# A message-passing layer on one core: running sums and extremes of a tile move from PE and SBUF to DVE and PSUM

## The chip, the cores and the metric

The kernel runs on one core of one Trainium2 chip. Its time is the device time of one execution in microseconds. Engines are named as in the profile: PE (TensorE, with PEld its weight loads), DVE (VectorE), ACT (ScalarE), POOL (GpSimd) and SP (SyncE, which only starts DMAs here). The kernel before was run three times besides the profiled execution.

## What is computed

There are N = 3125 nodes with D = 128 features and 53,125 directed arcs (src, dst), one of each node to itself among them. Three layers follow each other, each in this way:

```
msg  = concat(h[src], h[dst]) @ Mw.T + Mb
s1, s2, mx, mn = segment sum of msg, of msg*msg, segment max, min over dst
var  = relu(s2/deg - (s1/deg)^2);  std = sqrt(var + 1e-30)
agg  = concat(mx, mn, std, var)
u    = concat(h, agg, agg*amp(deg), agg*att(deg)) @ Uw.T + Ub
h    = leaky_relu(batch_norm(u) @ mix_w.T + mix_b) + h
h    = elu(layer_norm(h))
```

In the reference's layer the self loops are added a second time (loops are appended to the given arcs), and after the third layer the input is added and normed once more. The part of the message that depends on h[dst] is the same for all arcs of a node; what is left to gather is one row p = h @ Mw_src + Mb per arc, and the row of its squares.

## The kernel before

**Tiles and groups.** Nodes are sorted by their number of arcs and cut into T = 25 tiles of 128. A tile t gathers PLAN[t] rows per node: 8 for the first tile, 23 for the last but one, 27 for the last, 406 over all. Slots beyond a node's own arcs hold its own row again. Rows are gathered in groups of up to GW = 4 (the list GROUPS, L92 to L104, 111 groups); a tile's first group always has 4, its second the odd rest if there is one, and the last tile ends with a single row. They land in the buffer G, a ring of R = 16 groups. A gathered row has 256 elements in layers 1 and 2: p, which is compared, and its squares, so that both can be summed. In layer 0 a 257th element holds the rank of the source node.

**Three layers, two stages each.** Stage A gathers and aggregates and makes the update u; stage B norms, mixes and makes the next rows p, which are stored to HBM (p_by_rank) before the next layer's gathers can begin.

**Stage A by engine.** Each engine has a program of its own, in order; they meet in semaphores, and the loop variable n counts groups.

- POOL (`gather`, L532 to L550) issues one indirect DMA per row of 128 nodes. From group 16 on it waits until DVE has compared, and PE has summed, group n - 15 (and in layer 0 until ACT has copied the ranks out).
- PE (`sums`, L664 to L691) adds the rows to a tile's sums in PSUM: a matmul of the identity with the base rows (L674), then one per gathered row (L689). One matmul in fp32 shows as two in the trace. It then does, for the finished tile: four transposes of the aggregates (`turn`, L699) one group after the tile's end, the update products (`update`, L709 and L712) two groups after it, and the transpose of the update (`turn_update`, L719) four groups after it. PSUM banks 0 and 1 hold the sums, 2 and 3 the turned aggregates, 4 and 5 the products, each by t % 2.
- ACT squares the mean from the sums in PSUM (`square_mean`, L846), makes the deviation (L850) and copies the turned aggregates (`copy_turned`, L857) one group later, the first part of the product (`copy_product`, L863) two and the turned update (`copy_update`, L869) four groups after the tile's end.
- DVE (`compare`, L1128 to L1163) keeps maxima and minima in acc in SBUF, four rows side by side: a tile's first comparison takes its first and its first full later group (L1140), an odd rest group is added (L1147), then each full group takes two operations of 512 elements (L1162, L1163). `close` (L1229) folds the four columns with four operations, `extremes` (L1239) takes in the tile's own row. `variance` (L1251) comes one group after the tile's end, `combine` (L1258), which makes the update out of three products, four, and `statistics` (L1265) six.

Nodes with too many arcs for tile 24 borrow room in tile 0: their partial sums and extremes are moved by PE (L678 to L686) at the start of tile 24.

The signal of PE that a tile's chain waits for is set by the last instruction of each of these steps: `pe_used` (sums of a group), `agg_turned`, `z_done` (update products), `u_turned`. The order in each engine's stage A is:

```
DVE:  statistics(n-6), combine(n-4), variance(n-1), compare(n), close, extremes
ACT:  copy_update(n-4), copy_product(n-2), deviation(n-1), copy_turned(n-1), square_mean(n)
PE:   sums(n), turn_update(n-4), update(n-2), turn(n-1)
```

## Time and profile before

| | us |
|---|---|
| median of three runs | 2193.98 |
| lowest and highest | 2188.68, 2201.49 |
| profiled execution, its own time | 2176.93 |
| its span, first to last instruction | 2175.1 |
| PE busy in the span | 1220.4 |
| DVE, ACT, POOL busy | 710.2, 313.6, 1289.9 |
| mean granted TensorE clock | 0.772 of full speed |

Busy time is what an engine's instructions took. The idle time in front of a group of instructions is given with what ended it: another engine's instruction, a DMA, "issue" (nothing that the profile shows) or "remote" (a signal whose source the profile did not find). Times in a timeline count from the start of the span.

### The profile page before, as it was taken

The page shows a single profiled execution, that of the slowest core. Times are in us where ns is not written, and L with a number is a line of the kernel's source. Part 1 is how long each engine was busy: PE and PEld are TensorE (multiplying, and loading weights), DVE is VectorE, ACT ScalarE, POOL GpSimd, SP SyncE. Part 2 cuts the span into 40 slices and gives each one's busy share as a digit, 9 for nine tenths or more (in the row PEclk, how much of TensorE's full clock was granted, in tenths as well). Part 3 has the DMA queues.
Part 4 walks back from the last instruction along what each step waited for, and adds up shares of the span by engine and source line. Part 5 has one row for each costly group of instructions (what it writes and reads, how often), then busy time and mean ns, then how long its engine had stood idle before and what let it go on. Part 6 is the DMA issues. An engine that isn't in the chain of part 4 may idle for free.

```text
span 2175.1 us, 14665 instructions
## 1 busy us (share of the span) xinstructions
PE 1220.4 (56%) x4692; PEld 874.1 (40%) x4692; DVE 710.2 (33%) x1711; ACT 313.6 (14%) x807; POOL 1289.9 (59%) x1344
## 2 busy tenths in 40 slices
PE   5330665565555682275475753784156566654585
PEld 5220444454444541154353542552144344443452
DVE  8700322332223351023232321353033233322344
ACT  0110410110000153010010000035010000000015
POOL 2756476677666407666666767505756666766604
PEclk9855787787777796587787876897588778777798
DMA  6253233333333213233333333203322333333200
GB/s 61 60 154 94 59 97 87 86 92 94 90 90 91 63 66 110 83 94 87 93 88 88 94 90 94 78 29 117 104 78 84 94 91 87 95 89 95 85 15 30
DMA packets 88488, 183.62 MB, mean 84 GB/s; under 512 B 31790, under 2 KB 47489, under 8 KB 88409
## 3 DMA queue, kind: packets, MB, share of 16 engines
q0 software_dynamic: 61264, 164.22, 26.8%
q1 hardware_dynamic: 27150, 18.51, 3.8%
q8 instruction: 35, 0.57, 0.1%
q14 instruction: 39, 0.32, 0.0%
HBM read 169.06 MB, written 14.98 MB: 85 GB/s over the span
## 4 chain that ended last, share of the span: by engine, by line
another core or an unknown queue 44%; PE 30%; issue 14%; ACT 6%; DVE 4%; POOL 1%; DMA 1%; SPq 0%; DVEq 0%; POOLq 0%
PE ps L689 13%; PE ps L712 8%; PE ps L709 1%; PE ps L699 1%; ACT base L830 1%; POOL out_h L560 1%; PE ps L719 1%; PE ps L674 1%; ACT msq L846 1%; PE ps L739 1%; PE ps L639 1%; PE ps L754 1%; ACT u_sb L863 1%; ACT agg L850 1%
## 5 line engine op out<-in xcount | busy, mean ns | idle before, releaser
L548 POOL DMA_INDIRECT G<-p_by_rank,index x812 | 796.0, 980 | 532.3 <-issue 229.4
L689 PE MATMUL ps<-G,wide_ident 128*128 128x256 f32 x2436 | 636.7, 412 | 17.3 <-DMA G<-p_by_rank,index 17.3
L689 PEld LDWEIGHTS ps<-G,wide_ident 128*128 128x128 f32 x2436 | 501.2, 210 | 116.4 <-DMA G<-p_by_rank,index 20.7
L548 POOL DMA_INDIRECT G<-p_by_node,index x406 | 402.8, 992 | 219.0 <-issue 119.8
L712 PE MATMUL ps<-w_u_sb,aggT 128*128 128x384 f32 x600 | 272.9, 610 | 310.4 <-issue 231.4
L1261 DVE SCALAR_TENSOR_TENSOR u_sb<-ps,amp,u_sb 128x128 f32<-128x128 f32 x75 | 26.3, 351 | 941.3 <-ACT u_sb L863 647.3
L712 PEld LDWEIGHTS ps<-w_u_sb,aggT 128*128 128x128 f32 x600 | 141.4, 242 | 441.6 <-issue 305.0
L699 PE MATMUL ps<-wide_ident,agg 128*128 128x128 f32 x300 | 61.2, 339 | 234.7 <-ACT agg L850 128.9
L699 PEld LDWEIGHTS ps<-wide_ident,agg 128*128 128x128 f32 x300 | 42.1, 171 | 257.9 <-ACT agg L850 139.2
L719 PE MATMUL ps<-wide_ident,u_sb 128*128 128x128 f32 x75 | 23.9, 318 | 195.2 <-DVE u_sb L1263 116.3
L857 ACT ACTIVATE aggT<-ps 128x512 f32<-128x512 f32 x75 | 44.8, 597 | 463.6 <-remote 357.4
L1140 DVE TENSOR_TENSOR acc<-G 128x512 f32<-128x512 f32 x150 | 96.3, 683 | 40.8 <-DMA G<-p_by_rank,index 39.6
L863 ACT ACTIVATE u_sb<-ps 128x128 f32<-128x128 f32 x75 | 20.8, 278 | 571.0 <-remote 340.3
L719 PEld LDWEIGHTS ps<-wide_ident,u_sb 128*128 128x128 f32 x75 | 11.1, 148 | 207.0 <-DVE u_sb L1263 123.4
L1253 DVE SCALAR_TENSOR_TENSOR var<-ps,rdeg,msq 128x128 f32<-128x128 f32 x75 | 26.1, 349 | 198.6 <-ACT msq L846 101.4
L1162 DVE TENSOR_TENSOR acc<-acc,G 128x512 f32<-128x512 f32 x126 | 86.4, 686 | 5.2 <-issue 0.2
L1163 DVE TENSOR_TENSOR acc<-acc,G 128x512 f32<-128x512 f32 x126 | 86.4, 685 | 0.0
L709 PE MATMUL ps<-w_own,hT 128*128 128x384 f32 x150 | 76.2, 596 | 0.0
L869 ACT ACTIVATE uT<-ps,v_sb 128x128 f32<-128x128 f32 x75 | 27.6, 367 | 332.5 <-remote 201.7
L560 POOL DMA_INDIRECT out_h<-G,index x25 | 25.1, 1004 | 69.0 <-ACT G L924 62.6
L639 PE MATMUL ps<-w_p_sb,hT 128*128 128x128 f32 x150 | 24.1, 307 | 60.8 <-issue 54.5
L1233 DVE TENSOR_TENSOR acc<-acc 128x256 f32<-128x256 f32 x150 | 57.2, 423 | 2.6
(202 smaller groups left out, 1108.2 us busy)
## 6 DMA issues: line engine op xcount, KB each, us to landing
G<-p_by_rank,index POOLq DMA_INDIRECT x812
G<-p_by_node,index POOLq DMA_INDIRECT x406
p_by_rank<-base SPq DMA_DIRECT2D x12, 512.0 KB, 3.0
p_by_node<-G SPq DMA_DIRECT2D x6, 514.0 KB
w_u_sb<-in_w_u SPq DMA_DIRECT2D x3, 768.0 KB
x_r<-rows_by_rank SPq DMA_DIRECT2D x1, 1600.0 KB
windows<-src_pad SPq DMA_DIRECT2D x1, 1118.0 KB, 22.6
index<-rows_by_rank SPq DMA_DIRECT2D x1, 468.0 KB
```

The costliest lines, as they stand in the source:

```text
L548: g.indirect_dma_start(G[:, n % R, j, 0:w], None, table, bass.IndirectOffsetOnAxis(ap=index[:, t, k0 + j:k0 + j + 1], axis=0))\
L560: g.indirect_dma_start(out, bass.IndirectOffsetOnAxis(ap=index[:, t, NODE:NODE + 1], axis=0), o_sb[:, (t // 4) % 2, (t % 4) * D:(t % 4 + 1 ...
L639: ins = mm(ps[:, 4 + c % 2, i * D:(i + 1) * D], hT[:, hot(t0 + i)], w_p_sb[:, :], start=True, stop=True)
L689: ins = mm(out_ps, ident[:, :], G[:, n % R, k, 0:2 * D], start=False, stop=n in END and k == nk - 1)
L699: ins = nc.tensor.transpose(ps[:, 2 + t % 2, i * D:(i + 1) * D], agg[:, t % 2, i * D:(i + 1) * D], ident[:, :])
L709: mm(z, hT[:, hot(t)], w_own[:, :], start=True, stop=False)
L712: ins = mm(z, aggT[:, t % 2, i * D:(i + 1) * D], w_u_sb[:, i, :], start=False, stop=i == 3)
L719: nc.tensor.transpose(ps[:, 7, 0:D], u_sb[:, t % 2, :], ident[:, :]).then_inc(u_turned.sem, 1)
L1140: ins = TT(acc[:, i, :, :], first, here, op)
L1162: TT(acc[:, 0, :, :], acc[:, 0, :, :], here, ALU.max)
L1163: TT(acc[:, 1, :, :], acc[:, 1, :, :], here, ALU.min).then_inc(dve_used.sem, 1)
L1233: ch.step(TT(acc[:, i, 0:2, :], acc[:, i, 0:2, :], acc[:, i, 2:4, :], op))
```

## The change

The sums move from PE to DVE, and the running values of a tile from SBUF to PSUM: `run` (sums of p and of its squares, four rows side by side, banks 0 and 1), `top` (bank 6) and `low` (bank 3). ACT copies a tile's first group there (`begin`). DVE adds and compares each later group with three operations (`accumulate`), takes in the node's own row after the second group (`own_rows`), and closes the tile with three reductions into `tot` and `agg` in SBUF. PE keeps `turn`, `update` and `turn_update`, with one PSUM bank each for the turned aggregates (2) and the product (4) in place of two. The borrowed rows are moved after tile 1 and put into tile 24's base rows after tile 2. POOL no longer waits for PE.

```diff
@@ POOL, gather
                         pool.wait_ge(dve_used.sem, dve_used.at(l, n - R + 1))
-                        pool.wait_ge(pe_used.sem, pe_used.at(l, n - R + 1))
@@ PE
-            def sums(l, n):
...
             def turn(l, t):
                 pe.wait_ge(std_ready.sem, std_ready.at(l, t + 1))
                 pe.wait_ge(low_ready.sem, low_ready.at(l, t + 1))
-                if t >= 2:
-                    pe.wait_ge(agg_copied.sem, agg_copied.at(l, t - 1))
+                if t >= 1:
+                    pe.wait_ge(agg_copied.sem, agg_copied.at(l, t))
@@ PE, stage_a
+                for t in range(T):
+                    if t == 0 and l < L - 1:
                         weight_sums(l)
+                    turn(l, t)
+                    update(l, t)
+                    turn_update(l, t)
+                    if t == 1:
+                        lend(l)
@@ ACT
+            def begin(l, t):
+                n = tile_groups[t][0]
+                act.wait_ge(gathered[n % R].sem, gathered[n % R].at(l, slot_before[n]))
+                if t:
+                    act.wait_ge(low_ready.sem, low_ready.at(l, t))
+                f(run, G[:, n % R, :, 0:2 * D], ACT.Copy)
+                f(top, G[:, n % R, :, 0:D], ACT.Copy)
+                f(low, G[:, n % R, :, 0:D], ACT.Copy).then_inc(begun.sem, 1)
@@ ACT, stage_a
+                for n in range(NG + 3):
                     if l == 0 and n < NG:
                         keep_ranks(l, n)
+                    if n < NG and GROUPS[n][1] == 0:
+                        begin(l, GROUPS[n][0])
+                    if n - 1 in END:
+                        copy_product(l, END[n - 1])
+                    if n - 3 in END:
+                        copy_update(l, END[n - 3])
                     if n in END:
                         square_mean(l, END[n])
+                        deviation(l, END[n])
+                        copy_turned(l, END[n])
@@ DVE
+            def accumulate(l, n):
+                t, j, _, nk = GROUPS[n]
+                if j == 0:
+                    return
                 dve.wait_ge(gathered[n % R].sem, gathered[n % R].at(l, slot_before[n]))
...
+                if j == 1:
+                    dve.wait_ge(begun.sem, begun.at(l, t + 1))
+                else:
+                    dve.wait_ge(dve_used.sem, dve_used.at(l, n))
+                here = G[:, n % R, 0:nk, 0:D]
+                TT(run[:, 0:nk, :], run[:, 0:nk, :], G[:, n % R, 0:nk, 0:2 * D], ALU.add)
+                TT(top[:, 0:nk, :], top[:, 0:nk, :], here, ALU.max)
+                TT(low[:, 0:nk, :], low[:, 0:nk, :], here, ALU.min).then_inc(dve_used.sem, 2 if j == 1 else 1)
+                if j == 1:
+                    own_rows(l, n)
@@ DVE, close
+                sums = v.tensor_reduce(tot[:, t % 2, :], run.rearrange("p k f -> p f k"), AX.X, ALU.add)
+                sums.then_inc(summed.sem, 1) if whole else ch.step(sums)
+                most = v.tensor_reduce(agg[:, t % 2, 0:D], top.rearrange("p k d -> p d k"), AX.X, ALU.max)
+                ch.step(most)
+                least = v.tensor_reduce(agg[:, t % 2, D:2 * D], low.rearrange("p k d -> p d k"), AX.X, ALU.min)
+                least.then_inc(low_ready.sem, 1) if ends else ch.step(least)
@@ DVE, stage_a
+                for n in range(NG + 3):
...
                     if n < NG:
+                        accumulate(l, n)
                         if n in CLOSE:
                             close(l, n)
                         if n in END:
+                            variance(l, END[n])
+                    if n - 2 in END:
+                        combine(l, END[n - 2])
+                    if n - 3 in END:
+                        statistics(l, END[n - 3])
+                        if END[n - 3] == 2:
+                            borrow(l)
```

## Rows read from the trace of the kernel before

**Rows 1.** The page, part 1: busy us, share of the span, instructions.

```profile
PE 1220.4 (56%) x4692; PEld 874.1 (40%) x4692; DVE 710.2 (33%) x1711; ACT 313.6 (14%) x807; POOL 1289.9 (59%) x1344
```

**Rows 2.** Windows, the three aggregation stages: length, then busy us per engine.

```profile
137.00:785.00 648.00, 362.62 (x1336) 266.86 (x1337) 189.62 (x488) 85.51 (x290) 402.82 (x406) 0.76 0.33 89
...
819.00:1450.00 631.00, 353.18 (x1255) 256.36 (x1255) 181.62 (x460) 67.60 (x165) 397.90 (x406) 0.76 0.30 86
...
1485.00:2115.00 630.00, 351.33 (x1251) 256.10 (x1252) 181.24 (x458) 67.50 (x166) 398.13 (x406) 0.76 0.29 85
```

**Rows 3.** One line's instructions, POOL's gathers of layer 1: duration min/median/max, then idle.

```profile
L548 POOL DMA_INDIRECT G<-p_by_rank,index x406: 943/949/1467, 819.4 to 1405.9; - x136
...
  remote: 64.3, 21
  DVE acc L1163: 6.4, 2
  PE ps L689: 4.9, 12
```

**Rows 4.** Timeline in layer 1: start, busy, instruction, idle before it.

```profile
871.58 0.60 ACT L857 ACTIVATE aggT<-ps 128x512 f32<-128x512 f32 x1 [35.43 <-issue]
...
1227.47 1.09 POOL L548 DMA_INDIRECT G<-p_by_rank,index  x1 [0.30 <-issue]
...
1231.93 0.37 ACT L869 ACTIVATE uT<-ps,v_sb 128x128 f32<-128x128 f32 x1 [8.38 <-remote]
...
1233.11 1.29 DVE L1140 TENSOR_TENSOR acc<-G 128x512 f32<-128x512 f32 x2
...
1233.77 1.46 POOL L548 DMA_INDIRECT G<-p_by_rank,index  x1 [0.30 <-issue]
...
1255.06 1.12 PE L699 MATMUL ps<-wide_ident,agg 128*128 128x128 f32 x4 [6.41 <-issue]
...
1273.71 0.95 POOL L548 DMA_INDIRECT G<-p_by_rank,index  x1 [0.37 <-issue]
...
1278.60 0.60 ACT L857 ACTIVATE aggT<-ps 128x512 f32<-128x512 f32 x1 [23.59 <-remote]
...
1280.07 0.94 POOL L548 DMA_INDIRECT G<-p_by_rank,index  x1 [5.41 <-remote]
```

**Rows 5.** Timeline at the end of layer 1's stage, after POOL's last gather.

```profile
1407.62 0.60 ACT L857 ACTIVATE aggT<-ps 128x512 f32<-128x512 f32 x1 [1.15 <-issue]
...
1436.92 0.28 DVE L1245 TENSOR_TENSOR agg<-acc,base 128x128 f32<-128x128 f32 x1
```

**Rows 6.** Groups by form, layer 1's stage (819 to 1450): busy, mean ns, idle before.

```profile
L548 POOL DMA_INDIRECT G<-p_by_rank,index x406 | 397.9, 980 | 264.6 <-issue 114.0 <-DMA p_by_rank<-base 75.0 <-remote 64.3
L689 PE MATMUL ps<-G,wide_ident 128*128 128x256 f32 x812 | 211.8, 411 | 8.4 <-DMA G<-p_by_rank,index 8.4
...
L1140 DVE TENSOR_TENSOR acc<-G 128x512 f32<-128x512 f32 x50 | 32.1, 683 | 19.8 <-DMA G<-p_by_rank,index 19.8
...
L1233 DVE TENSOR_TENSOR acc<-acc 128x256 f32<-128x256 f32 x50 | 19.1, 423 | 0.9
...
L857 ACT ACTIVATE aggT<-ps 128x512 f32<-128x512 f32 x25 | 14.9, 597 | 167.0 <-remote 114.1 <-issue 40.8 <-PE ps L699 12.1
...
L869 ACT ACTIVATE uT<-ps,v_sb 128x128 f32<-128x128 f32 x25 | 9.2, 367 | 134.3 <-remote 97.1 <-PE ps L719 34.0 <-issue 3.3
...
L1261 DVE SCALAR_TENSOR_TENSOR u_sb<-ps,amp,u_sb 128x128 f32<-128x128 f32 x25 | 8.8, 351 | 310.9 <-ACT u_sb L863 177.1 <-issue 133.9
...
L863 ACT ACTIVATE u_sb<-ps 128x128 f32<-128x128 f32 x25 | 6.9, 278 | 178.8 <-remote 89.5 <-PE ps L712 75.0 <-issue 14.2
```

**Rows 7.** Groups by form, whole span: two DVE reductions, and an input from PSUM.

```profile
L1033 DVE TENSOR_REDUCE small<-base 128x25 f32<-128x1600 f32 x1 | 3.0, 2974 | 0.0
L1154 DVE TENSOR_TENSOR acc<-acc,ps 128x128 f32<-128x128 f32 x6 | 1.5, 284 | 0.1
L1066 DVE TENSOR_REDUCE small<-base 128x6 f32<-128x210 f32 x3 | 1.1, 373 | 0.4 <-DVE base L1064 0.3
```

More of the change, by code:

```diff
@@ L260, in build @@
         ps = ctx.enter_context(nc.psum_tensor("ps", [P, 8, 512], FP32))
+        run = ps[:, 0:2, :].rearrange("p b (k f) -> p (b k) f", f=2 * D)
+        low, top = (ps[:, b, :].rearrange("p (k d) -> p k d", d=D) for b in (3, 6))
         s_const = sem("constants_set")
@@ L296, in build @@
         w_ready = Signal(sem("own_weights_ready"), 1)
+        p_low = Signal(sem("p_bias_lowered"), 1)
         p_shift = Signal(sem("p_weight_sums"), 1)
@@ new lines, in weight_sums, with lend @@
+                pe.wait_ge(w_ready.sem, w_ready.at(l, 1))
+                mm(ps[:, 5, 0:D], ones_d[:, :], w_p_sb[:, :], start=True, stop=True).then_inc(p_shift.sem, 1)
+            def lend(l):
+                if l < L - 1:
+                    pe.wait_ge(p_low.sem, p_low.at(l, 1))
+                pe.wait_ge(lent_sums.sem, lent_sums.at(l, 1))
+                mm(ps[:, 5, 0:2 * D], shift[0:PADS, :], base[0:PADS, 0, S1:S2 + 1, :].rearrange("p a d -> p (a d)"),
+                   start=True, stop=True)
+                pe.wait_ge(lent_extremes.sem, lent_extremes.at(l, 1))
+                for i, own in ((2, TOP), (3, LOW)):
+                    mm(ps[:, 5, i * D:(i + 1) * D], shift[0:PADS, :], base[0:PADS, 0, own, :],
+                       start=True, stop=False)
+                    ins = mm(ps[:, 5, i * D:(i + 1) * D], ident[0:LAST, :], base[0:LAST, T - 1, own, :],
+                             start=False, stop=True)
+                ins.then_inc(lent_moved.sem, 1)
@@ new lines, in accumulate @@
+                if n not in CLOSE and n in END:
+                    sums, most, least = tot[:, t % 2, :], agg[:, t % 2, 0:D], agg[:, t % 2, D:2 * D]
+                    TT(sums, sums, G[:, n % R, 0, 0:2 * D], ALU.add).then_inc(summed.sem, 1)
+                    TT(most, most, G[:, n % R, 0, 0:D], ALU.max).then_inc(dve_used.sem, 1)
+                    TT(least, least, G[:, n % R, 0, 0:D], ALU.min).then_inc(low_ready.sem, 1)
+                    return
+                if j == 1:
+                    dve.wait_ge(begun.sem, begun.at(l, t + 1))
+                else:
+                    dve.wait_ge(dve_used.sem, dve_used.at(l, n))
@@ new lines, in accumulate, with own_rows @@
+                here = G[:, n % R, 0:nk, 0:D]
[4 more added lines that the diff above has]
+                    own_rows(l, n)
+            def own_rows(l, n):
+                t = GROUPS[n][0]
+                if t % 4 == 0:
+                    dve.wait_ge(base_ready.sem, base_ready.at(l, t // 4 + 1))
+                dve.wait_ge(dve_used.sem, dve_used.at(l, n + 1))
+                ch.step(TT(run[:, 0, :], run[:, 0, :], base[:, t, S1:S2 + 1, :].rearrange("p a d -> p (a d)"), ALU.add))
+                if t:
+                    ch.step(TT(top[:, 0, :], top[:, 0, :], base[:, t, TOP, :], ALU.max))
+                    ch.step(TT(low[:, 0, :], low[:, 0, :], base[:, t, LOW, :], ALU.min))
+                ch.wait()
@@ new lines, in borrow @@
+            def borrow(l):
+                dve.wait_ge(base_ready.sem, base_ready.at(l, NC))
+                dve.wait_ge(lent_moved.sem, lent_moved.at(l, 1))
+                rows = base[:, T - 1, S1:S2 + 1, :].rearrange("p a d -> p (a d)")
+                ch.step(TT(rows, rows, ps[:, 5, 0:2 * D], ALU.add))
+                for i, own, op in ((2, TOP, ALU.max), (3, LOW, ALU.min)):
+                    rows = base[:, T - 1, own, :]
+                    ch.step(TT(rows, rows, ps[:, 5, i * D:(i + 1) * D], op))
+                ch.wait()
@@ L1229, in close @@
             def close(l, n):
+                t = GROUPS[n][0]
+                whole, ends = n in END, n in END and t > 0
                 dve.wait_ge(dve_used.sem, dve_used.at(l, n + 1))
-                both = ((0, ALU.max), (1, ALU.min))
-                for i, op in both:
-                    ch.step(TT(acc[:, i, 0:2, :], acc[:, i, 0:2, :], acc[:, i, 2:4, :], op))
-                ch.wait()
-                for i, op in both:
-                    ch.step(TT(acc[:, i, 0, :], acc[:, i, 0, :], acc[:, i, 1, :], op))
@@ new lines, in close, with lend @@
+                if not ends:
+                    ch.wait()
+                if t == 0:
+                    lend(l)
+            def lend(l):
+                most, least = agg[:, 0, 0:D], agg[:, 0, D:2 * D]
+                v.tensor_copy(base[0:PADS, 0, TOP, :], most[0:PADS, :])
+                v.tensor_copy(base[0:PADS, 0, LOW, :], least[0:PADS, :]).then_inc(lent_extremes.sem, 1)
+                dve.wait_ge(lent_extremes.sem, lent_extremes.at(l, 1))
+                TT(most, most, base[:, 0, TOP, :], ALU.max)
+                TT(least, least, base[:, 0, LOW, :], ALU.min).then_inc(low_ready.sem, 1)
```

133 lines of the change are left out of this document (22 added, 111 removed).

## The prediction

> **What bounds the kernel now.** I read the page first. No engine is full: PE is busy 56% of the span, POOL 59%, DVE 33%, ACT 14% [rows 1]. The windows by stage put 1909 of the 2175 us into the three aggregation stages (648, 631 and 630 us); what lies between them is the short stage B [rows 2]. The change touches only those three, so I work on the middle one and multiply by three.
>
> In that stage POOL issues 406 gathers between 819.4 and 1405.9, 587 us [rows 3]. One gather is 0.949 us at the median and the usual gap behind it is 0.30 us [rows 3, 4], so a POOL that never waited would need 406 x 1.249 = 507 us. The rest: gathers are 0.980 us in the mean [rows 6], which makes 406 x 0.031 = 12.6 us; and POOL waits 64.3 + 6.4 + 4.9 = 75.6 us for buffers [rows 3], of which 35 x 0.30 us would be there anyway, so 65.1 us. That closes the account to 2 us. POOL stopped for "remote" 21 times, 3.06 us each.
>
> The timeline shows what a stop is made of, and it is a surprise. PE's four transposes of tile 17 run at 1255.06, but ACT, which waits for nothing but their signal, starts only at 1278.60, after 23.59 us of "remote" [rows 4]. POOL had issued without a break until 1274.66; 3.9 us after it stopped the signal is there, and at 1280.07 POOL gets buffers again. Another: POOL stops at 1228.56, and the copy of the update's turn, 8.38 us late, starts at 1231.93, 3.4 us after it. When POOL has no gathers left, the same copy starts at 1407.62 after 1.15 us of idleness, the transposes themselves [rows 5]. So **PE's signals are late while POOL issues back to back**, and seem to be released when it stops. ACT lost 114.1, 89.5 and 97.1 us of "remote" before its three copies in this stage, and DVE 310.9 us before the update sum [rows 6], twelve us per tile. All other engines follow: work is held up, the ring of 16 groups fills, POOL stops some 3 us, PE's signals get through, the others advance quickly (from the last gather at 1405.9 [rows 3] to the last tile's extremes at 1436.92, 14 groups in 31 us [rows 5]). That these waits pace the stage, and not PE's 353 busy us of 631 [rows 2], is what I build on.
>
> **Removed.** Per layer 812 PE instructions of 411 ns with G (211.8 us) and 50 of the same size for the base rows (20 us), and DVE's compares and closing: 32.1 us for the 50 operations of L1140, so 54 to 58 for the 84 of the same size in L1162 and L1163, 19.1 at L1233, and with the smaller ones about 150 us [rows 6]. None of these ends the stage's waits by itself, so by themselves they are worth nothing except at the tail. PE's signals per tile fall from 7.4 (4.4 groups, turn, product, update's turn) to 3; the one in front of the variance goes, the other three stay, in series.
>
> **Added on DVE.** A pair of 512-element operations takes 1.29 us (1233.11 [rows 4]), so the second costs 0.61; the step per element is (683 - 423)/256 = 1.02 ns [rows 6]. A group of four rows now costs 1.20 + 0.61 + 0.61 = 2.4 us; 306 rows per layer (406 less the 25 first groups) at 512 elements make 160 us, and 85 x 3 x 0.08 us of overhead 20: 180 us. Own rows: 0.42 + 0.29 + 0.29 less overlap, 0.95 us per tile. Closing is three reductions of 1024, 512 and 512 elements. The trace has two rates: 210 elements with unit step in 373 ns, 1600 with a long step in 2974 ns, 1.86 ns each [rows 7]. So 2.4 to 3.9 us per tile; the step is long here, but in PSUM, which no row shows; I take 3.2. With variance, update sum and statistics, five operations of 128 elements at 0.35 us or less (351 ns at L1261 [rows 6]), 0.6, 0.7 and 0.3 us per tile, DVE is at about 180 + 24 + 80 + 15 + 18 + 7 = 325 us of a 587 us stage. It doesn't become the bound, if the PSUM destination is free. No row of before has DVE writing PSUM; reading it costs nothing (284 ns at L1154 [rows 7] against 423 - 128 x 1.02 = 292 from SBUF). Bounds: the same price, or double; I take the same, since the reads show no extra.
> The Trainium skill (Perfetto Trace Analysis, "Optimizing Scalar/DVE Operations") speaks against the change here: a fixed 125 ns for DVE on PSUM against 60 on SBUF. By it the 255 operations would cost 17 us more per layer; the row with a PSUM input does not show it.
>
> **Added on ACT.** 0.60 us for 512 elements and 0.28 for 128 [rows 6] give 0.83 ns per element, so a tile's three copies take 1.02 + 0.60 + 0.60 less overlap, 2.1 us, 52 us per layer on an engine that was busy 68 of 631. But they stand in a bad place: ACT now does square, deviation and the turned copy of tile t, and only then the copies of tile t + 1, and DVE can't accumulate tile t + 1 before them. Before, DVE and PE went on up to four groups behind a late turning signal; now nothing of the next tile moves.
>
> **The slow gathers.** The 12.6 us above 0.949: those I saw lie beside DVE operations with both inputs in SBUF (1.46 us at 1233.77 beside L1140 [rows 4]). The new operations read one input from PSUM. Between 0 and 12.6 us I take the whole.
> The Trainium skill (SBUF, "Who interferes with whom") has the same: DVE with two SBUF inputs contends with GpSimd's reads, with at most one it does not. The row agrees.
>
> **One tile unhindered**, after: close, then 0.37 square, 0.6 variance, 0.4 deviation, 0.9 transposes, 0.6 copy, 2.1 first group = 5.0; accumulate 7.2; own 0.95; close 3.2; update and statistics 1.0: 17.4 us. POOL needs 16.2 x 1.249 = 20.3 us per tile. So without late signals POOL would set the pace. With them, each stop costs more than before: the 3.4 us until the signal, then copy 0.6, first group 2.1 and the first accumulation (1.7 on average) before any buffer is free, 7.8 us; or, where the product or the update's turn was late, 3.4 + 0.3 + 0.7 + 2.4 = 6.8 us. Mean 7.1. The same sum for before is 3.4 + 0.3 + 0.7 + 1.3 = 5.7, while the trace has 3.06, as groups come free in between; I scale by 7.1/5.7, get 3.8 us, and take off the usual gap: 3.5. Number of stops: 21 before; as a whole tile now hangs on its turning signal I take one per tile, 25. So 25 x 3.5 = 88 us, beside the short waits for DVE and PE (11.3 us less 14 gaps, 7): 507 + 88 + 7 + 2 = 604 us for the gathers, +17.
>
> **The tail.** Behind the last gather 14 or 15 groups are left, in both. Before: 31 us. Now tile 23: 2.2 + 1.9 + 1.0 + 4 x 2.4 + 1.0 + 3.2 = 19, 4.6 to the next tile's first group, tile 24 1.3 + 1.0 + 5 x 2.4 + 1.0 + 3.2 + 0.9 + 1.0 = 20.4, together 44 to 45: +14. What follows (1436.92 to 1447.01) stays.
>
> Sum: (17 + 14) x 3 = +93 us. The profiled execution took 2176.93 us (span 2175.1), 17 us under the median of the runs, 2193.98; **2194 + 93 = 2287 us**.
>
> **Rivals.** (A) *Signals are less late.* PE sends 3 signals per tile in place of 7.4, and if each has to be let through by itself, the critical ones no longer queue behind those of the sums. For: the late ones come one by one. Against: at 835 to 911, when there were few, the first copy waited 35.4 us all the same [rows 4]. If half of the 65 us of stops goes and the slow gathers with it, 45 us per layer at an unchanged tail: 2194 - 135 = 2059. The floor is 507 + 20 us and a tail of 12 (25 less): -85 per layer, 1939. (B) *No change*: dearer stops and tail against the 12.6 us and fewer stops, 2194. (C) *PSUM as destination costs double*: 2.4 us more per group, 306/4 x 2.4 = 184 us, DVE at 510 plus ACT and PE in series 5.0 x 25 = 125, together 635, and the stops' 3.4 us x 20: 703, so +116 and a tail of +32: 2194 + 444 = 2638. It decides as soon as a group of four takes over 4 us. (D) *It doesn't do what it says*: not possible, the matmuls with G are gone from the text.
>
> **Chances.** My case 0.46, C 0.07, B 0.10, A 0.37. Between 0.5% either way (11 us, about what a measurement of this kernel can tell from no change) I put 0.09; slower 0.54, faster 0.37. Range: A's half way point inside, its floor outside (0.12), C outside (0.07): 2040 to 2460. My own case alone: 2215 to 2420 (18 to 25 stops, 3.5 to 6 us each, closing 2.4 to 3.9 us).
>
> **What would show it.** PE under 40% busy, DVE near 50%, gathers at 0.95 us mean; ACT's turned copy with "remote" waits that stay at about 115 us or more per layer; POOL's waits for DVE or remote at 80 to 110 us per layer in 20 to 27 stops; 44 us from the last gather to the last extreme. Wrong if POOL's waits drop under 50 us (A), or if the add into PSUM takes over 1.6 us (C).

## The result, and the profile after

The kernel after takes **2244.15 us** (median of 10 runs, 2223.74 to 2254.09), the kernel before in the same measurement 2191.47: a ratio of 1.022, 95% interval 1.019 to 1.026. It is 2.2% slower. The profiled execution took 2235.91 us, with a span of 2234.0.

The page's busy times after, to be read against [rows 1]:

```profile
PE 690.9 (31%) x2106; PEld 393.1 (18%) x2106; DVE 1081.2 (48%) x1972; ACT 467.7 (21%) x1032; POOL 1246.5 (56%) x1344
```

PE lost nearly half of its work and DVE has half as much again, as intended. Neither is full. Where do the 59 us by which the span grew come from? First POOL's line in layer 1, as in [rows 3]:

```profile
L551 POOL DMA_INDIRECT G<-p_by_rank,index x406: 943/949/1071, 842.5 to 1427.6; - x136
...
  issue: 129.6, 389
...
  DVE ps L1146: 71.4, 16
```

From the first to the last gather it is 585.1 us; before it was 586.5. The list puts 71.4 us of waiting down to DVE, 16 times, where the kernel before has 75.6 us in 35. These counts mislead in both kernels: some of the stops are only the usual gap of 0.30 us, and some long ones stand under "issue", as this one does, right behind a late product:

```profile
1364.20 0.28 ACT L862 ACTIVATE u_sb<-ps 128x128 f32<-128x128 f32 x1 [20.85 <-remote]
...
1368.84 0.95 POOL L551 DMA_INDIRECT G<-p_by_rank,index  x1 [8.72 <-issue]
```

With every gap over 0.4 us in front of a gather counted, whatever its label, POOL stopped 21 times for 72 us in layer 1 before and 15 times for 82 us after: fewer stops, but longer ones. The gathers themselves took 13 us less (385.1 us busy against 397.9 in [rows 6]). The two nearly cancel, and **the length of the gather phase did not change**. Now the end of the stage. These timeline rows are POOL's last gather of layer 1 and the batch norm's aggregate that closes the stage, first of the kernel before:

```profile
1405.90 0.96 POOL L548 DMA_INDIRECT G<-p_by_rank,index  x1 [0.31 <-issue]
...
1445.10 0.83 DVE L1295 BATCH_NORM_AGGREGATE mv<-bstats 128x2 f32<-128x150 f32 x1
```

and of the kernel after:

```profile
1427.57 0.95 POOL L551 DMA_INDIRECT G<-p_by_rank,index  x1 [0.30 <-issue]
...
1487.45 0.83 DVE L1307 BATCH_NORM_AGGREGATE mv<-bstats 128x2 f32<-128x150 f32 x1
```

39.2 us against 59.9: +20.7. The same two differences for the other layers are 35.4 and 56.0, 39.6 and 59.2. The three tails together are 114.2 us before and 175.1 after, 61 us more, while the three gather phases together are 4 us shorter. So **all of the added time lies behind the last gathers**, when POOL has nothing more to issue and the others work off the ring.

What works there? The windows of the two tails (columns: stretch, PE, PEld, DVE, ACT, POOL busy, granted clock, DMA share, GB/s), before:

```profile
1407.00:1445.10 38.10, 34.61 (x150) 26.18 (x148) 20.50 (x51) 5.61 (x14) 0.00 (x0) 1.00 0.05 11
```

and after:

```profile
1428.50:1487.40 58.90, 19.66 (x45) 10.90 (x45) 40.75 (x69) 10.35 (x22) 0.02 (x1) 0.62 0.03 7
```

Before, PE ran for 34.6 of 38.1 us at the full clock, with DVE beside it for 20.5. After, DVE runs for 40.8 of 58.9 and waits in the rest. The timeline after shows the wait, once a tile:

```profile
1454.45 0.40 ACT L849 ACTIVATE agg<-agg,eps_std 128x128 f32<-128x128 f32 x1 [1.31 <-DVE agg L1267]
...
1454.91 1.12 PE L689 MATMUL ps<-wide_ident,agg 128*128 128x128 f32 x4 [13.01 <-ACT agg L849]
...
1456.06 0.60 ACT L856 ACTIVATE aggT<-ps 128x512 f32<-128x512 f32 x1 [1.21 <-PE ps L689]
1456.55 1.02 ACT L834 ACTIVATE ps<-G 128x1024 f32<-128x1024 f32 x1
...
1458.02 0.59 ACT L836 ACTIVATE ps<-G 128x512 f32<-128x512 f32 x1
...
1458.72 0.70 DVE L1144 TENSOR_TENSOR ps<-ps,G 128x512 f32<-128x512 f32 x1 [4.30 <-ACT ps L836]
```

DVE has finished a tile at 1454.4 and can't start the next until 1458.72, since ACT's copies of the next tile's first group stand behind the turned copy. Two parts of the work that ran side by side (sums on PE, extremes on DVE) are now in one row on DVE, with this hand-off in it.

The costs of the single operations, in groups by form, whole span:

```profile
L551 POOL DMA_INDIRECT G<-p_by_rank,index x812 | 770.2, 948 | 594.7 <-issue 258.7 <-DMA p_by_rank<-base 195.0 <-DVE ps L1146 141.1
L1144 DVE TENSOR_TENSOR ps<-ps,G 128x1024 f32<-128x1024 f32 x201 | 246.6, 1227 | 188.7 <-ACT ps L836 112.6 <-issue 70.8
L1145 DVE TENSOR_TENSOR ps<-ps,G 128x512 f32<-128x512 f32 x201 | 138.6, 689 | 0.0
L1242 DVE TENSOR_REDUCE tot<-ps 128x256 f32<-128x1024 f32 x75 | 91.9, 1225 | 2.5
```

And the late signals, in layer 1's stage (842 to 1488), ACT's three copies behind PE, against [rows 6]:

```profile
L856 ACT ACTIVATE aggT<-ps 128x512 f32<-128x512 f32 x25 | 14.9, 597 | 72.7 <-remote 48.6 <-PE ps L689 13.2 <-issue 10.8
...
L868 ACT ACTIVATE uT<-ps,v_sb 128x128 f32<-128x128 f32 x25 | 9.2, 367 | 47.5 <-PE ps L711 29.3 <-issue 13.6 <-remote 4.6
...
L862 ACT ACTIVATE u_sb<-ps 128x128 f32<-128x128 f32 x25 | 6.9, 278 | 224.1 <-remote 189.8 <-PE ps L704 31.4 <-issue 2.9
```

The "remote" waits were 114.1 (turned), 89.5 (product) and 97.1 (update's turn), 301 us; they are 48.6, 189.8 and 4.6, 243 us. The lateness has mostly moved to the product. One such case in the timeline after:

```profile
1114.66 4.64 PE L704 MATMUL ps<-w_u_sb,aggT 128*128 128x384 f32 x8 [1.35 <-issue]
...
1129.46 0.95 POOL L551 DMA_INDIRECT G<-p_by_rank,index  x1 [0.30 <-issue]
1135.73 0.28 ACT L862 ACTIVATE u_sb<-ps 128x128 f32<-128x128 f32 x1 [19.16 <-remote]
...
1139.45 0.95 POOL L551 DMA_INDIRECT G<-p_by_rank,index  x1 [9.04 <-DVE ps L1146]
```

The products end at 1119.3; ACT sees them 16.4 us later, 5.3 us after POOL has stopped. ACT had 19 "remote" waits of over 3 us in this gather phase. Six of them ended 2.6 to 10.3 us after POOL's last gather before a stop, and these six stops make 56 of the 82 us. The other 13 ended with a gather still running or within 0.2 us of its end, so a late signal does not need a stop of POOL to arrive.

### The profile page after: what moved, and what is told of

Its sections match the earlier page's. It is cut to its first block, busy times and chain, and to the rows that moved or that the text cites. A ratio compares the mean times of both kernels' runs of the same rounds, so it can differ in the third digit from the quotient of the medians.

```text
span 2234.0 us, 9922 instructions
## 1 busy us (share of the span) xinstructions
PE 690.9 (31%) x2106; PEld 393.1 (18%) x2106; DVE 1081.2 (48%) x1972; ACT 467.7 (21%) x1032; POOL 1246.5 (56%) x1344
## 4 chain that ended last, share of the span: by engine, by line
issue 28%; DVE 27%; another core or an unknown queue 23%; PE 11%; ACT 8%; POOL 1%; DMA 0%; DVEq 0%; SPq 0%; ACTq 0%; POOLq 0%
DVE ps L1144 7%; DVE ps L1145 5%; DVE ps L1146 4%; PE ps L704 4%; DVE tot L1242 3%; PE ps L689 2%; ACT ps L834 2%; PE ps L701 1%; DVE agg L1244 1%; DVE agg L1246 1%; ACT ps L836 1%; ACT ps L835 1%; DVE u_sb L1272 1%; POOL out_h L563 1%
## 5 line engine op out<-in xcount | busy, mean ns | idle before, releaser
L551 POOL DMA_INDIRECT G<-p_by_rank,index x812 | 770.2, 948 | 594.7 <-issue 258.7
L1144 DVE TENSOR_TENSOR ps<-ps,G 128x1024 f32<-128x1024 f32 (+3 forms) x255 | 285.2, 1119 | 451.2 <-ACT ps L836 251.5
L704 PE MATMUL ps<-w_u_sb,aggT 128*128 128x384 f32 x600 | 300.6, 662 | 83.7 <-ACT aggT L856 56.9
L1145 DVE TENSOR_TENSOR ps<-ps,G 128x512 f32<-128x512 f32 (+3 forms) x255 | 161.8, 635 | 0.0
L1146 DVE TENSOR_TENSOR ps<-ps,G 128x512 f32<-128x512 f32 (+3 forms) x255 | 161.8, 634 | 0.0
L862 ACT ACTIVATE u_sb<-ps 128x128 f32<-128x128 f32 x75 | 20.8, 278 | 626.4 <-remote 517.5
L842 ACT ACTIVATE msq<-tot,rdeg 128x128 f32<-128x128 f32 x75 | 30.1, 401 | 454.1 <-DVE tot L1242 297.5
L701 PE MATMUL ps<-w_own,hT 128*128 128x384 f32 x150 | 111.5, 847 | 0.0
L1242 DVE TENSOR_REDUCE tot<-ps 128x256 f32<-128x1024 f32 x75 | 91.9, 1225 | 2.5
L834 ACT ACTIVATE ps<-G 128x1024 f32<-128x1024 f32 x75 | 76.5, 1020 | 0.0
L494 POOL DMA_INDIRECT base<-windows,row_i x25 | 26.8, 1072 | 48.1 <-DVE row_i L1006 40.8
L1246 DVE TENSOR_REDUCE agg<-ps 128x128 f32<-128x512 f32 x75 | 51.1, 681 | 0.0
```

The costliest lines, as they stand in the source:

```text
L551: g.indirect_dma_start(G[:, n % R, j, 0:w], None, table, bass.IndirectOffsetOnAxis(ap=index[:, t, k0 + j:k0 + j + 1], axis=0))\
L701: mm(z, hT[:, hot(t)], w_own[:, :], start=True, stop=False)
L704: ins = mm(z, aggT[:, t % 2, i * D:(i + 1) * D], w_u_sb[:, i, :], start=False, stop=i == 3)
L834: f(run, G[:, n % R, :, 0:2 * D], ACT.Copy)
L1144: TT(run[:, 0:nk, :], run[:, 0:nk, :], G[:, n % R, 0:nk, 0:2 * D], ALU.add)
L1145: TT(top[:, 0:nk, :], top[:, 0:nk, :], here, ALU.max)
```

## The experiments

The experiments were made on three chips. On that of e1, e2, e3 and e7 the kernel before took 2169 us, on that of e4, e9, e11 and e14 2170, on that of e15 to e18 2190, which is like the 2191 of the first measurement. So times are compared by their ratio to before on the same chip, and after's is 1.022; and between a trace of one of the first two chips and one of the others, up to 22 us in all, some 7 us a layer, can be the chip's doing. The table has, from each trace, the time from the first to the last gather in layers 0, 1 and 2 and from there to the aggregate (differences of the starts, as above); the name is that of the run, in part shortened.

```
kernel               ratio  [95%]            gathers, us           tails, us          sum of tails
before                -                      605.6  586.5  585.9   35.4  39.2  39.6   114.2
after                1.022 [1.019, 1.026]    605.5  585.1  582.9   56.0  59.9  59.2   175.1
e1_no_pe             0.989 [0.980, 0.998]    590.2  560.5  562.4   45.0  54.4  54.4   153.8
e15_dve_light        0.975 [0.971, 0.979]    596.3  571.5  569.1   32.8  36.9  39.3   109.0
e7_deep              1.009 [1.005, 1.012]    602.0  573.7  574.8   49.4  50.6  50.2   150.2
e9_pair              1.025 [1.019, 1.030]    595.0  588.8  589.3   55.9  53.3  52.8   162.1
e4_pool_rest         1.014 (one run)         593.5  582.5  582.5   53.3  52.9  52.8   159.0
e17_before_rest      0.999 [0.996, 1.002]    602.8  584.8  586.1   33.6  42.6  38.9   115.2
e2_after_ring8       1.001 [0.998, 1.004]    600.9  598.1  590.9   33.6  29.8  30.6    94.0
e14_sbuf_ring8       0.997 [0.994, 1.000]    607.2  594.0  592.4   27.5  31.3  35.8    94.6
e3_before_ring8      0.971 [0.965, 0.978]    607.6  584.7  579.4   16.3  12.6  27.8    56.8
e11_before_ring4     0.968 [0.965, 0.971]    610.0  583.1  584.0   15.4  14.1  14.1    43.6
e16_before_r4_rest   0.973 [0.970, 0.976]    614.7  586.4  589.4   15.3  13.9  13.3    42.5
e18_pair_r4_rest     0.970 [0.967, 0.973]    600.7  592.5  584.8   17.1  15.9  16.1    49.1
```

Two theories stood at the start. Theory 1: PE's late signals pace the gather phases. The rival: the gathers' path itself, at some 1.44 us a gather, does.

### No PE in the loop (e1_no_pe)

```diff
-                    turn(l, t)
-                    update(l, t)
-                    turn_update(l, t)
...
-                act.wait_ge(agg_turned.sem, agg_turned.at(l, t + 1))
+                act.wait_ge(std_ready.sem, std_ready.at(l, t + 1))
+                act.wait_ge(low_ready.sem, low_ready.at(l, t + 1))
...
-                f(aggT[:, t % 2, :], ps[:, 2, :], ACT.Copy).then_inc(agg_copied.sem, 1)
+                f(aggT[:, t % 2, :], agg[:, t % 2, :], ACT.Copy).then_inc(agg_turned.sem, 1)
```

(ACT's other two copies likewise read SBUF and wait for ACT and DVE.)

> The changed kernel with PE taken out of the aggregation stage: the four transposes, the update products and the update's transpose are left out (so the update is not computed; ACT copies stand in, of the same or smaller size, and DVE's work is the same). Theory 1 (PE's signals that come late under POOL's gathers fill the ring and stop POOL): the 406 gathers of layer 1 fall from 585 us to 507 to 530, and the stage's tail by some 5 us. Rival 2 (the gather path itself sustains only about 1.44 us per gather, whoever consumes): they stay at 575 to 590 us with POOL waiting for something else. Rival 3 (DVE's 17 us per tile with ACT's first-group copies is the bound): they fall by under 20 us.

Measured: 2144.28 us, ratio 0.989; gathers of 561 and 562 us in layers 1 and 2, not near the floor of 507. Theory 1 as it stood fails: with PE out of the loop some 20 to 25 us a layer go (up to 7 of them the chip's), of the 78 above the floor. None of the three forecasts was met; nearest is the third, under 20 us, which later runs had to test. The run is also no clean test of theory 1, since DVE's groups show new waits (the lines are the closing reduction, the clamp behind the variance, and the update sum):

```profile
L1240 DVE TENSOR_REDUCE tot<-ps 128x256 f32<-128x1024 f32 x75 | 91.9, 1225 | 102.3 <-remote 70.8 <-issue 24.3 <-DVE ps L1144 6.2
...
L1270 DVE SCALAR_TENSOR_TENSOR u_sb<-aggT,amp,u_sb 128x128 f32<-128x128 f32 x75 | 26.4, 352 | 107.9 <-remote 77.6 <-DVE ps L1156 16.3 <-issue 8.6
L1265 DVE TENSOR_SCALAR agg<-var 128x128 f32<-128x128 f32 x75 | 18.4, 246 | 113.7 <-remote 82.7 <-issue 26.2 <-DVE var L1262 3.7
```

L1265 waits for nothing but DVE's own operation just before it. In the kernel after the same operation (L1267) was preceded by 2.6 us of idleness in the whole run; here by 113.7. The timeline of this run in layer 1, with POOL issuing throughout:

```profile
892.95 0.34 DVE L1262 SCALAR_TENSOR_TENSOR var<-tot,rdeg,msq 128x128 f32<-128x128 f32 x1
893.84 0.94 POOL L551 DMA_INDIRECT G<-p_by_rank,index  x1 [0.30 <-issue]
895.09 0.95 POOL L551 DMA_INDIRECT G<-p_by_rank,index  x1 [0.30 <-issue]
896.21 0.23 DVE L1265 TENSOR_SCALAR agg<-var 128x128 f32<-128x128 f32 x1 [2.92 <-remote]
896.34 0.95 POOL L551 DMA_INDIRECT G<-p_by_rank,index  x1 [0.30 <-issue]
```

And the same two operations in the kernel after, also with POOL issuing throughout:

```profile
1109.43 0.95 POOL L551 DMA_INDIRECT G<-p_by_rank,index  x1 [0.30 <-issue]
...
1109.69 0.34 DVE L1264 SCALAR_TENSOR_TENSOR var<-tot,rdeg,msq 128x128 f32<-128x128 f32 x1
1110.07 0.36 DVE L1267 TENSOR_SCALAR agg<-var 128x128 f32<-128x128 f32 x1
...
1110.68 0.94 POOL L551 DMA_INDIRECT G<-p_by_rank,index  x1 [0.30 <-issue]
```

So lateness is not a property of PE. In the gather phase of layer 1 this signal of DVE was 1.5 to 2.9 us late for 16 of 22 tiles here, and for none of 22 in the kernel after, though there too each of them fell between two gathers that followed each other without a stop. POOL's issuing alone does not make a signal late; what else it takes, these runs don't show.

### Late steps put off, three buffers (e7_deep)

```diff
-        agg = sb("agg", [P, 2, 4 * D])
+        agg = sb("agg", [P, 3, 4 * D])
...
-                        copy_turned(l, END[n])
+                    if n - 4 in END:
+                        copy_turned(l, END[n - 4])
...
-                    if n - 2 in END:
-                        combine(l, END[n - 2])
+                    if n - 8 in END:
+                        combine(l, END[n - 8])
```

(ACT's product copy goes to 8 and its last copy to 12 groups behind, DVE's update sum to 8 and its statistics to 12; PE runs the turn of one tile's update, then the products of the next, then the transposes of the one after it.)

> The changed kernel with nothing left out, but every step that waits for a signal of PE is put off: turned copy 4 groups after the tile's end, product copy and update sum 8, update copy and statistics 12; PE takes tile s's transposes, tile s-1's products and tile s-2's transpose together; three buffers for agg. Theory 1: PE's signals may be 15 us late without holding anyone; gathers 507 to 535 us per layer, tail 55 us or less, whole kernel 1950 to 2080 us. Rival 2: gathers stay at 575 to 590, whole kernel 2220 to 2260. If PE's signals are each late by more than 20 us in a row, between the two.

Measured: 2185.76 us, ratio 1.009: by the ratio 30 us of the 49 that the change costs are won back. 25 of them are in the tails (150 against 175 us), where the first-group copies no longer queue behind the turned copy: DVE's wait for them in layer 1's tail is 2.29 us, where it had been 4.30 for each of two tiles. The gather phases of layers 1 and 2 are 11 and 8 us shorter, of which the chip may explain most. At 574 and 575 us they lie at the rival's lower edge and far from theory 1's 535: more slack for late signals hardly helps.

### DVE's running additions cut to one element (e15_dve_light)

```diff
-                TT(run[:, 0:nk, :], run[:, 0:nk, :], G[:, n % R, 0:nk, 0:2 * D], ALU.add)
+                TT(run[:, 0:1, 0:1], run[:, 0:1, 0:1], G[:, n % R, 0:1, 0:1], ALU.add)
```

(and both comparisons likewise.)

> The kernel after, with DVE's running additions and comparisons cut to one element each (the output is not the reference's: the rows of all groups but a tile's first and its last single one are left out of the sums and extremes); the closes, PE's and ACT's work and all signals are as before, ring of 16. Theory 1 (in the gather phases DVE's 2.5 us a group stand in series with PE's late signals, and the sum of both, not GpSimd, sets 585 us a layer): with some 7 to 8 us a tile less the gather phases fall to 510 to 550 us and the tails from 59 to 25 to 40, the time to 1980 to 2090. Theory 2 (a late signal takes what slack there is, or the gathers' path has a limit of its own near 1.44 us a gather): the gather phases stay at 570 or more, only the tails shrink, and the time is 2120 to 2180.

Measured: 2133.98 us, ratio 0.975. The additions did get cheap:

```profile
L1144 DVE TENSOR_TENSOR ps<-ps,G 128x1 f32<-128x1 f32 x255 | 40.8, 160 | 513.0 <-ACT ps L836 258.4 <-issue 249.2 <-DVE ps L1146 0.2
```

DVE's busy time fell from 1081 to 598 us, 161 a layer, and the gather phases only from 585.1 to 571.5 and from 582.9 to 569.1 in layers 1 and 2: theory 2 in the main. That answers the third forecast of e1: DVE's work does not set the phase. The tails fell from 175 to 109 us, that is below before's. In the gather phases the time went into waits for the product's signal instead: 673.9 us of "remote" in 39 waits before ACT's L862, where after has 517.5. Of the 103 us between this ratio and after's (0.047 of 2190), 66 are tails and 37 gathers.

### The ring of 8 groups, in after and in before

```diff
-    R = 16
+    R = 8
+    RA = 16
...
-        G = sb("G", [P, R, GW, W])
+        G = sb("G", [P, RA, GW, W])
```

> The changed kernel with a ring of 8 groups in place of 16. If the tail of 59 us from the last gather to the batch norm's statistics is the ring's content at DVE's pace, it falls to about 35 us. If POOL's long unbroken runs make PE's signals late, shorter runs make them prompter and the gathers stay at 585 or fall; if the ring is needed as slack, they rise to 600 to 650. Whole kernel: tail alone -70 us, so 2170; with longer gathers 2220 to 2370.

> The kernel before with a ring of 8 groups in place of 16. Tail 39 us to about 25; gathers 587 us as they are or 600 to 650 by the same two theories. Whole kernel 2150 to 2350.

Measured: after 2170.05 us (1.001), before 2108.40 (0.971). In after the tails went from 175 to 94 us, in before from 114 to 57, at the price of 13 and 8 us in the gathers of after's layers 1 and 2, and none in before. For before the forecast of 2150 to 2350 us was missed. For after the 2170 us met the forecast only by the chip: the ratio makes it 2194 on that of the first measurement. The end of layer 1 in before with 8 groups:

```profile
1384.58 0.95 POOL L549 DMA_INDIRECT G<-p_by_rank,index  x1 [0.30 <-issue]
...
1397.20 0.83 DVE L1296 BATCH_NORM_AGGREGATE mv<-bstats 128x2 f32<-128x150 f32 x1
```

12.6 us instead of 39.2. The ring's depth is how far POOL can get ahead, and what it got ahead has to be worked off when it has finished. (Layer 2's tail only fell to 27.8 us: there a turned copy started 3.6 us after POOL's last gather, behind a "remote" wait of 8.29 us.) In before, sixteen groups bought no shorter gather phase than eight; in after they did, but less than they cost in the tails.

### The ring of 4 groups in before (e11_before_ring4)

The same edit with R = 4.

> The kernel before with a ring of 4 groups instead of 16 (8 gave 2108 us). Theory 1 (the stretch after the last gather is the backlog that the ring lets the other engines build up): the tail falls from 12 to 27 us with 8 groups to 8 to 14. Theory 2 (the ring's slack also bridges PE's late signals, of 10 to 38 us, that is 8 to 30 gathers, and 4 groups hold 16): the gather phases grow from 585 us, by 10 us a layer or more. With both the time is 2110 to 2180; theory 1 alone gives 2075 to 2105.

Measured: 2103.38 us, ratio 0.968: tails of 14 to 15 us, gathers of 583 and 584. This is theory 1 alone (2075 to 2105). The fear that 4 groups don't bridge the late signals was unfounded: POOL's waits for others' work over the whole run, in the list of waits (us, times, longest), first before, then with 4 groups, are

```profile
POOL G L548 <- remote: 128.1, 39, 11.3
```

```profile
POOL G L549 <- remote: 125.0, 41, 4.4
```

Fewer long stops, more short ones, the same sum. The time is within the uncertainty of that with 8 groups.

### Sums and extremes in SBUF (e14_sbuf_ring8)

```diff
-        run = ps[:, 0:2, :].rearrange("p b (k f) -> p (b k) f", f=2 * D)
-        low, top = (ps[:, b, :].rearrange("p (k d) -> p k d", d=D) for b in (3, 6))
+        run, low, top = G[:, 12, :, 0:2 * D], G[:, 13, :, 0:D], G[:, 14, :, 0:D]
```

(with the ring of 8; the rows lie in the part of the ring that is then free.)

> The kernel after with a ring of 8 groups (2170 us) and the running sums and extremes in SBUF instead of PSUM, in the space of the ring that is free. Theory 1 (PSUM as a destination costs DVE nothing, and what it brings is that DVE no longer reads two operands from SBUF while GpSimd issues): the 1024-element addition stays within 3% of 1227 ns, the mean gather goes back from 0.946 to 0.97 to 0.99 us, and the time is 2165 to 2185. Theory 2 (the PSUM destination was dear): the addition gets 100 ns or more shorter and the time falls under 2150. The reduction over the four rows should be within 5% of its 1225 ns in theory 1; if a strided read from SBUF is slower, by the 2974 ns for 1600 elements of the start's reduction it is 1.9 us and the time up to 2200.

Measured: 2166.38 us, ratio 0.997, as with PSUM (1.001).

```profile
L551 POOL DMA_INDIRECT G<-p_by_rank,index x812 | 818.4, 1008 | 508.4 <-issue 242.0 <-DMA p_by_rank<-base 138.6 <-DVE G L1146 127.8
...
L1144 DVE TENSOR_TENSOR G<-G 128x1024 f32<-128x1024 f32 x201 | 244.9, 1219 | 135.8 <-ACT G L836 72.0 <-issue 58.5
L1242 DVE TENSOR_REDUCE tot<-G 128x256 f32<-128x1024 f32 x75 | 141.4, 1886 | 2.6
```

The addition costs 1219 ns where PSUM had 1227: the destination is free. The reduction over the four rows costs 1886 ns from SBUF and 1225 from PSUM, and the gathers take 1.008 us, where the PSUM kernel with this ring has 0.946. Both go PSUM's way, and the time is the same all the same: 60 ns times 406 gathers are 24 us a layer that POOL lost, and the phases are 594.0 and 592.4 us against 598.1 and 590.9. POOL stopped that much less: its gaps over 0.4 us come to 69 us in layer 1, against 98 in the PSUM kernel with this ring.

### Without ACT's copies (e9_pair)

```diff
-                    if n < NG and GROUPS[n][1] == 0:
-                        begin(l, GROUPS[n][0])
...
-                    dve.wait_ge(begun.sem, begun.at(l, t + 1))
+                    dve.wait_ge(gathered[first % R].sem, gathered[first % R].at(l, slot_before[first]))
...
+                    F = G[:, first % R, :, :]
+                    TT(run[:, 0:nk, :], F[:, 0:nk, 0:2 * D], G[:, n % R, 0:nk, 0:2 * D], ALU.add)
...
```

> The kernel after, with ACT's three copies taken out: DVE's first step of a tile reads the tile's first two groups and writes the sums, highest and lowest rows into PSUM itself (rows that the second group does not have are copied by DVE). Theory 1 (the 59 us from the last gather to the batch norm's aggregate are a chain that runs over DVE, ACT and back: in the tail of layer 1 DVE waits 4.30 us at each tile for the copies, which stand behind the copy of the turned rows in ACT's queue): about 4 us per tile of the tail go, 2 to 4 tiles a layer, so the tail falls to 43 to 51 us and the time by 25 to 50 us, to 2185 to 2215, the gather phases at 575 to 590. Theory 2 (PE's turn and product take the place of the wait: DVE then waits for the copied product instead): the tail stays at 55 us or more and the time is 2225 to 2245.

Measured: 2220.00 us, and a ratio of 1.025, so no gain on after; the microseconds alone mislead here, since this chip ran before in 2170. The tails are 6 us shorter in layers 1 and 2, not 8 to 16: with the hand-off gone, DVE waits for the product a little later.

```profile
1442.14 0.28 ACT L862 ACTIVATE u_sb<-ps 128x128 f32<-128x128 f32 x1 [4.35 <-PE ps L704]
1442.52 0.35 DVE L1283 SCALAR_TENSOR_TENSOR u_sb<-ps,amp,u_sb 128x128 f32<-128x128 f32 x1 [3.51 <-ACT u_sb L862]
```

3.51 us of the 4.30 came back in this place. And the gathers rose from 0.948 to 0.959 us, as the new operations read both inputs from SBUF. Mostly theory 2.

### A rest for POOL between groups

```diff
+                    if l or n:
+                        pool.wait_ge(s_rest, l * NG + n)
+                    g.memset(rest_sb[:, :], 0.0).then_inc(s_rest, 1)
```

(behind each group's gathers; in after, in before, in before with the ring of 4, and in after with the ring of 4 and without ACT's copies.)

> The kernel after with one GpSimd memset of 256 elements between two groups of gathers, each waiting for the one before. Theory 1 (signals are late because GpSimd issues gathers with no other instruction between them, and a short rest lets them through): PE's signals come within 3 us, the stops of 79 to 82 us a layer fall under 40, and the time is at most 2240 though the memsets cost 100 times 0.3 to 0.5 us a layer. Theory 2 (a rest of under a microsecond does nothing to them): the stops stay or shrink only by what the memsets take, and the time is 2230 to 2330.

> The kernel before, ring of 16, with the same memset after each group. In the kernel after it brought 36 us of span: 17 in layer 0's gathers, 20 in the three tails, nothing in the gathers of layers 1 and 2. Theory 1 (it acts on signals of all engines, whatever the consumer): before gains too, 15 to 40 us, to 2130 to 2155. Theory 2 (it only trades the stops for rests; before's tail is PE's work at full clock, 16.3 us busy of 16.3 in a tile): no gain, 2160 to 2200.

> The kernel before with a ring of 4 groups and a GpSimd memset of 256 elements (0.33 us) after each group of gathers. With a ring of 4 the time was 2103 us. Theory 1 (the memset lets PE's signals through sooner, and costs nothing, as the stops take it up): 2075 to 2098. Theory 2 (a ring of 4 has no slack, so 100 memsets a layer, of 0.33 us and an issue each, come on top): 2110 to 2170.

> The kernel after without ACT's copies (DVE adds the first two groups into PSUM), ring of 4, and the memset after each group. Theory 1 (the tail goes by the ring, and the hand-off and the late signals by the other two): tails of 16 to 24 us instead of 59, gather phases of 575 to 590, the time 2100 to 2145. Theory 2 (4 groups don't bridge the late product of after's one-buffer chain): the gather phases grow to 600 us or more and the time is 2155 to 2210.

In after: 2199.36 us, ratio 1.014 in a single run, tails of 159 us for 175. In before: 2188.51 us, ratio 0.999. In before with the ring of 4: 2127.47 us, 0.973, against 0.968 without it. The last one: 2122.01 us, 0.970. In after POOL's long gaps in layer 1, whatever their label, fell from 82 us to 57, not under 40 as theory 1 had it, and the phase only from 585.1 to 582.5: the memsets took what the waits gave, as in theory 2 (the time is below its range of 2230 to 2330; by the ratio it would be 2222 on the chip of the first measurement). The second run went by theory 2. So does the third in microseconds, but its chip ran before in 2190 and that of the ring of 4 alone in 2170: by the ratios the memsets cost it 11 us, with intervals that touch (0.965 to 0.971, 0.970 to 0.976), and its gathers are 3 to 5 us a layer longer. In before with the memsets, POOL's line of layer 1 reads:

```profile
L550 POOL DMA_INDIRECT G<-p_by_rank,index x406: 942/949/1476, 817.5 to 1402.4; - x136
...
  remote: 32.2, 11
```

and the memsets themselves, over the three layers:

```profile
L555 POOL MEMSET rest_sb<- 128x256 f32 x333 | 110.3, 331 | 0.1
```

37 us a layer of added work on the engine with the largest busy time, and the phase went from 586.5 to 584.8 us: "remote" stops fell from 64.3 us to 32.2. With all labels the long gaps fell from 72 us to 47, 25 us; the usual short gaps between POOL's instructions gave another 11. POOL's own work doesn't set the phase either. That the rests let late signals through was not shown: they gain nothing in before, and what they gained in after, 19 us by one run, lies in the tails. The fourth run is what its theory 1 expected (2100 to 2145): tails of 16 us with the ring of 4, and no gather phase more than 6 us longer than before's. It combines three edits; after with the ring of 4 alone was not run, so their shares are not known.

No version beats before with the ring of 4 (2103 us); after in its best form, e18, is level with it (0.970 against 0.968).

## Why the prediction was right, and where it was wrong

It forecast 2287 us, +93; the result is 2244, +53 in the medians and +59 in the spans, inside the range. That says little by itself: the range of 2040 to 2460 held gains and losses, and "slower" had a chance of 0.54. The sign came out right, but the split did not: +17 for a layer's gathers and +14 for its tail were forecast, about 0 and +20 are the traces' answer. That the sum was not further off is in part luck: the tail was taken too small and the gathers too large.

- **PE's work was worth nothing in the gather phase.** Right as far as the trace can say. PE's busy time in layer 1's stage fell from 353 to 174 us, and the phase did not move.
- **PE's signals are late while POOL issues back to back, and are released when it stops.** The first half is right (16.4 us at 1119.3), the second holds for 6 of 19. "Paced by PE's signals" was too narrow: e1_no_pe, with none of them, still needed 561 us, with DVE's own signals up to 2.9 us late.
- **The turned copy as the place of the harm.** Wrong. The text expected "remote" waits there of 115 us or more per layer; they fell to 48.6, and the product's rose from 89.5 to 189.8. The one-tile chain hangs on whichever signal of PE comes late.
- **25 stops of 3.5 us, 88 us.** This is the step that failed. "One stop per tile" was a guess, and made 95 us of stops with the short ones, 30 more than before's 65. There were 15, of 5.5 us each: 82 us, or 78 beyond the usual gaps, 11 to 12 more than before counted in the same way. That each stop would be dearer was right, and more so than forecast; that there would be more of them was wrong (21 before, 15 after). The cheaper gathers, 13 us, paid for the rest, so the phase stayed where it was. The count behind it was loose too: of before's 21 "remote" stops five are the usual gap, and five long ones stand under other labels. The runs show why such a sum can't be made stop by stop: what was added on POOL (37 us of memsets, 24 us of slower gathers) was given back almost whole by its stops and gaps, and taking 161 us of work from DVE shortened the phase by 14.
- **The slow gathers' 12.6 us.** Right: 0.980 to 0.948 us, 13 us a layer, and back to 1.008 with the sums in SBUF. The rule of the Trainium skill (SBUF — State Buffer, "Who interferes with whom"), that an operation of DVE with two inputs in SBUF contends with GpSimd's reads and one with at most one such input does not, agrees with both.
- **PSUM as a destination at the same price.** Right: 1227 ns against 1219, 689 against 684 to 686. Rival C is out. The Trainium skill (Perfetto Trace Analysis, "Optimizing Scalar/DVE Operations") gives DVE about 125 ns of overhead on PSUM against 60 on SBUF, an estimate of 65 ns more an operation. The rows show 8 or less, and they decide.
- **Single prices.** The group of four was put at 2.4 us; two of them begin 2.53 us apart (1443.95 and 1446.48 in the timeline). ACT's three copies took 2.06 us (1456.55 to 1458.61), forecast 2.1. Closing was put at 3.2; it takes 1.22 + 0.68 + 0.68 less overlap, 2.4 us, the lower bound: from PSUM, with its long step, the reduction of 1024 elements costs what an addition of 1024 does (1225 and 1227 ns). DVE's stage was put at 325 us and has 303.
- **The tail.** Mechanism right, size too small. Forecast: 44 to 45 us from the last gather to the last extreme. In the trace it is 50.2 (1427.57 to 1477.76): when the last gather starts, DVE has yet to finish the tile before the last two, whose variance comes at 1432.79. From there to the end it is 45. The other 1.5 us lie behind the last extreme, where it is 9.7 us instead of 8.2: the mean granted clock in the tail is 0.62 instead of 1.00, mostly the lower of its two levels, 1.2 GHz, with PE busy for 19.7 of 58.9 us where it had been busy for 34.6 of 38.1, and the last tile's eight update products take 3.81 us instead of 2.85.

Rival A, less late signals, had its premise partly right (301 us of "remote" became 243) and gained nothing by it. What stays open is the main thing of the gather phase: why in layers 1 and 2 it takes 569 to 598 us whatever is given to or taken from POOL, DVE or the ring, and 561 without PE. The floor by the gathers alone, 507, was not reached by any run, and a run with neither PE's signals nor DVE's work was not made. So a limit of the gathers' path is not shown. One at 1.44 us is excluded, since e1_no_pe's gathers came 1.38 us apart (561 us for 406); a lower one is not.

## What to carry to other kernels

When a producer runs ahead through a ring, read the stage as two numbers, first to last transfer and last transfer to the end; work moved onto the one consumer is paid in the second, even where it is hidden in the first. Try the ring's depth before moving work: here 4 groups instead of 16 gave 3.2%, and the kernel change cost 2.2%. Count stops by the length of the gap and not by the label in front of it: 12 us of long stops stood under "issue" here. And a stall summed stop by stop was no forecast here: the stops took up what was added or removed, so take the phase's length from a run in which the suspected engine's work is cut.

## What the runs showed of the hardware

- Signals can be late while POOL issues gathers back to back: PE's to ACT by 16.4 us in the case above, DVE's to itself by 2.92 us in e1_no_pe. In the kernel after the same signal of DVE was late for none of 22 tiles amid the same gathers. The cause was not found.
- A DVE reduction of 1024 elements to 256, the addends 256 elements apart, takes 1225 ns from PSUM and 1886 ns from SBUF; that of 512 elements 681 and 1010 ns.
- An addition into PSUM costs what one into SBUF does, 1227 and 1219 ns for 1024 elements, and leaves gathers beside it at 0.946 us instead of 1.008.
- 333 memsets of 0.33 us on POOL, the engine with the largest busy time, cost the kernel before nothing that was measured (ratio 0.999, 0.996 to 1.002).
